# Attention scores of 64 rows for two heads at once, rope sums on VectorE, in a gated cross-attention and feed-forward kernel

**Profile.** One profiled execution on the slowest core, in us unless ns is written; L12 is line 12 of the kernel. 1 busy time (PEld: TensorE's weight loads), 2 busy tenths in 40 slices (PEclk: granted clock), 3 DMA queues, 4 the chain that ended last, 5 costly groups with the idle time before them and its releaser, 6 DMA issues.

```text
span 1129.9 us, 15651 instructions
## 1 busy us (share of the span) xinstructions
PE 1011.4 (90%) x4957; PEld 499.8 (44%) x4957; DVE 868.5 (77%) x1413; ACT 602.1 (53%) x989; POOL 139.8 (12%) x132
## 2 busy tenths in 40 slices
PE   3989999998999999999999999998002999999998
PEld 2545666664744444444444444443000444444443
DVE  6788879755788898877688889999899955445551
ACT  5466677756333233333899996766799322111220
POOL 1345565653000000000000000000000000000000
PEclk9989999999999999999999999999555999999999
DMA  9963979577676556668888862232996545444440
GB/s 280 281 145 80 232 170 207 151 167 144 192 189 181 164 179 192 183 225 248 258 304 289 299 235 112 111 148 114 249 362 223 187 186 186 161 161 155 144 160 37
DMA packets 197602, 217.26 MB, mean 192 GB/s; under 512 B 141234, under 2 KB 150706, under 8 KB 195378
## 3 DMA queue, kind: packets, MB, share of 16 engines
q1 hardware_dynamic: 196736, 216.57, 63.0%
q10 hardware_dynamic: 818, 0.13, 0.1%
HBM read 106.56 MB, written 76.55 MB: 162 GB/s over the span
## 4 chain that ended last, share of the span: by engine, by line
PE 85%; issue 8%; DVE 4%; ACT 1%; DMA 1%; POOL 0%; POOLq 0%; ACTq 0%; DVEq 0%
PE bank L1314 42%; PE bank L1387 19%; PE bank L1261 7%; PE bank L1232 6%; PE bank L1406 3%; PE bank L1249 2%; PE bank L1247 2%; PE bank L1325 1%; PE bank L1197 1%; PE bank L1202 1%; PE bank L1244 1%; DMA arena<-in_L_xattn_rms_scale 1%; DVE arena L397 0%; DVE arena L537 0%; ACT arena L985 0%
## 5 line engine op out<-in xcount | busy, mean ns | idle before, releaser
L1314 PE MATMUL bank<-arena 128*128 (+1 forms) x2232 | 481.9, 379 | 0.0
L1314 PEld LDWEIGHTS bank<-arena 128*128 128x128 f16 x2232 | 218.4, 98 | 263.1
L1387 PE MATMUL bank<-arena 128*128 128x512 f16 x1008 | 217.7, 379 | 0.0
L1113 ACT ACTIVATE arena<-bank,arena 128x512 f32<-128x512 f32 x180 | 124.7, 701 | 153.4 <-PE bank L1314 122.9
L1387 PEld LDWEIGHTS bank<-arena 128*128 128x128 f16 x1008 | 98.6, 98 | 118.9
L1178 ACT ACTIVATE arena<-arena 128x1024 int16<-128x1024 f32 x42 | 48.3, 1149 | 160.0 <-DMA arena<-up_scratch 130.7
L900 DVE SCALAR_TENSOR_TENSOR arena<-arena 128x1024 int16<-128x1024 int16 x47 | 60.2, 1280 | 73.7 <-ACT arena L1178 73.3
L1197 PE MATMUL bank<-arena 128*128 128x512 f16 (+1 forms) x45 | 14.9, 489 | 88.6 <-DVE arena L864 83.0
L1232 PE MATMUL bank<-arena 128*128 128x512 f16 x384 | 90.3, 387 | 3.4 <-DVE arena L537 3.4
L1261 PE MATMUL bank<-arena 128*128 128x512 f16 x384 | 87.6, 379 | 0.0
L1427 POOL PARTITION_ALL_REDUCE arena<-arena x6 | 3.6, 594 | 602.5 <-DVE arena L746 259.6
(11 more groups left out here) (205 smaller groups left out, 1277.3 us busy)
## 6 DMA issues: line engine op xcount, KB each, us to landing
arena<-up_scratch SPq DMA_DIRECT2D x84, 512.0 KB, 5.0
gate_scratch<-arena SPq DMA_DIRECT2D x48, 512.0 KB, 3.8
arena<-gate_scratch SPq DMA_DIRECT2D x48, 512.0 KB, 4.9
up_scratch<-arena SPq DMA_DIRECT2D x48, 512.0 KB, 3.6
h_scratch<-arena SPq DMA_DIRECT2D x8, 1024.0 KB, 5.4
arena<-h_scratch SPq DMA_DIRECT2D x8, 1024.0 KB, 4.9
arena<-in_x SPq DMA_DIRECT2D x7, 1024.0 KB, 10.9
out<-arena SPq DMA_DIRECT2D x7, 1024.0 KB, 4.4
```

The lines of the kernel that those rows point to most:

```text
L1113: nc.scalar.activation(STG[:, k % 3, o % 2, :], banks[o % MM][:, :], ACT.Copy, scale=(u_undo if up else g_undo)[:, o:o + 1]).then_inc(stg_ ...
L1314: last = nc.tensor.matmul(banks[o % MM][:, :], W[:, W_AT[o], a, k, :], XT[:, cx, x_part, k, :], start=i == 0, stop=i == 3 * KD - 1)
L1387: last = nc.tensor.matmul(banks[par * TPC + tt][:, :], part[:, par, o, tt * P:(tt + 1) * P], WD[:, o // KD, :, a, o % KD, :], start=i == 0 ...
```

**Starting point.**

| what | value |
|---|---|
| median of 3 runs | 1133.89 us (1132.9 to 1135.38) |
| the profiled execution | 1131.75 us, its span 1129.9 us |
| TensorE busy | 1011.4 us (90%) |
| VectorE busy | 868.5 us (77%) |
| ScalarE busy | 602.1 us (53%) |
| GpSimd busy | 139.8 us (12%) |
| chain that ended last | PE 85%, issue 8%, DVE 4% |

**Reference program.**

```python
def _apply_rope(x, positions, max_wavelength=10000.0):
    ...
    x1, x2 = jnp.split(x, 2, axis=-1)
    out = jnp.concatenate([x1 * cos - x2 * sin, x2 * cos + x1 * sin], axis=-1)
...
xn = _rmsnorm(x, rms_scale)
mn = _rmsnorm(mem_seq, rms_scale)
q = jnp.einsum('BTD,NDH->BTNH', xn, q_w)
kv = jnp.einsum('BSD,cKDH->cBSKH', mn, kv_w)
k, v = (kv[0], kv[1])
...
q = _apply_rope(q, q_pos) * HEAD_DIM ** (-0.5)
k = _apply_rope(k, k_pos)
...
logits = jnp.einsum('BTKGH,BSKH->BKGTS', q, k, preferred_element_type=jnp.float32)
masked = jnp.where(mem_mask[:, None, None, None, :], logits, MASK_FILL)
probs = jax.nn.softmax(masked, axis=-1).astype(x.dtype)
enc = jnp.einsum('BKGTS,BSKH->BTKGH', probs, v).reshape(B, T, NUM_HEADS, HEAD_DIM)
return jnp.einsum('BTNH,NHD->BTD', enc, out_w)
...
x = x + jnp.tanh(g_xattn[0]) * _L0_xattn_ref(_layernorm(x, axis=-1), ctx_1024, mask_BxS2_bk0, ...)
x = x + jnp.tanh(g_ffn[0]) * _L0_ffn_ref(_layernorm(x, axis=-1), L0_ffn_w_gate, L0_ffn_w_up, L0_ffn_w_down)
```

**Patch.**

- The query weights are ordered so that one projection makes the same half (first or second 64 elements) of two heads: head A in partitions 0 to 63, head B in 64 to 127.
- `rope` writes the cosine and sine products of both halves into a small buffer, and `rotate` makes the two sums of the rotation from it on VectorE, once for every two projections, in fp32.
- `scores` takes two tiles at once. Each product contracts 64 rows, alternately rows 0 to 63 (into one bank) and rows 64 to 127 (into another), four heads of two tiles in two banks. The mask is added by a 64-row product for each bank, the mask row spread over all partitions.
- `row_max` takes the maxima of two tiles in one instruction over two banks; the banks are dealt out anew.
- In setup, the order of exponentials, row loads, row statistics and the first weight load is another.
- At the end of the attention stage the products that keep TensorE running (30 instead of 8) stand ahead of the wait for the last residual, and the first feed-forward products start when the high parts of two row tiles have been turned; the Sqrt table is loaded earlier.

```diff
@@ -67,7 +67,8 @@
     es = ExitStack()
     with es:
         arena = es.enter_context(nc.sbuf_tensor("arena", [P, 207 * KB // 4], F32))
-        banks = [es.enter_context(nc.psum_tensor(f"bank{i}", [P, 512], F32)) for i in range(8)]
+        all_banks = es.enter_context(nc.psum_tensor("banks", [P, 8 * 512], F32))
+        banks = [all_banks[:, i * 512:(i + 1) * 512] for i in range(8)]
         def sem(name):
             return es.enter_context(nc.semaphore(name))
...
@@ -149,8 +150,8 @@
         RK = view(STATS + 6976, [2, HD // 2], F32)
         ONES = view(STATS + 7488, [P], BF16)
-        QCS = view(72 * KB, [2, 2, NH, CHUNK], F32)
-        QC, QS = QCS[:, 0], QCS[:, 1]
+        RQ = view(72 * KB, [2, NH // 2, 2, CHUNK], F32)
+        TQ = view(88 * KB, [2, 4, CHUNK], F32)
         XN = view(104 * KB, [2, D], F32)
         XN0 = view(112 * KB, [2, D], F32)
         XR = [view(at_kb * KB, [2, D], F16) for at_kb in (108, 110, 152, 154)]
...
@@ -190,7 +191,7 @@
         MU8 = view(a0, [BATCH, CTX], U8)
         RMS = view(a0 + 256, [KD], F32)
         ca = view(a0 + 288, [BATCH], F32)
-        NMX = view(a0 + 352, [2, NH], F32)
+        NMX = view(STATS + 7808, [2, 2, 4], F32)
         RSUM = view(a0 + 384, [2, NH], F32)
         RINV = view(a0 + 416, [2, NH], F32)
         v_pow, v_scale, v_undo = (view(a0 + 464 + 4 * i, [1], F32) for i in range(3))
...
@@ -228,9 +229,16 @@
             return v[:, bass.ds(n, 1)]
+        by_bank = all_banks[:, :].rearrange("p (b a c) -> p b a c", b=8, a=4)
+
+        def pair_of_banks(i):
+
+            first, second = pair_banks(i)
+            return by_bank[:, first:second + 1:second - first]
+
         bank4 = [b[:, :].rearrange("p (a c) -> p a c", a=4) for b in banks]
-        QB, LB, OB, SPARE = (0, 1), (2, 3, 4), (5, 6), 7
+        QB, OB, SPARE = (0, 1), (7, 6), 5
         MM = 6
         TURN_B = (4, 5, 6, 7)
...
@@ -467,7 +476,7 @@
                 HH = HD // 2
                 kcos, ksin = (RK[:, i].unsqueeze(1).broadcast_to([P, BATCH, HH]) for i in range(2))
                 k1, k2 = KVN[:, :, 0, 0:HH], KVN[:, :, 0, HH:]
-                r1, r2 = KR[:, :, 0:HH], KR[:, :, HH:]
+                r1, r2 = KR[:, :, 0:HH], KR2[:, :, 0:HH]
                 dve.wait_ge(ld_small, 16 * N_SMALL)
                 dve.wait_ge(asteps, AS["knv1"])
                 posted(nc.vector.tensor_tensor(r1, k1, kcos, ALU.mult))
...
@@ -478,8 +487,8 @@
                 posted(nc.vector.tensor_tensor(r1, r1, KM[:, 0], ALU.subtract))
                 posted(nc.vector.tensor_tensor(r2, r2, KM[:, 1], ALU.add))
                 dve.wait_ge(steps, n_steps[0])
-                posted(nc.vector.tensor_copy(KR2[:, :, 0:HH], r2))
-                posted(nc.vector.tensor_scalar(KR2[:, :, HH:], r1, -1.0, None, ALU.mult))
+                posted(nc.vector.tensor_copy(KR[:, :, HH:], r1))
+                posted(nc.vector.tensor_copy(KR2[:, :, HH:], r2))
                 marks["kr"] = n_steps[0]
             def out_edge():
...
@@ -511,11 +520,11 @@
                                                       VWP[:, b, 0, n, :], ALU.mult, ALU.subtract))
                 marks[f"vwl{b}{n}"] = n_steps[0]
-            def row_max(m):
-
-                dve.wait_ge(scores_ready, at(m))
-                dve.wait_ge(exp_ready, at(m - 2))
-                nc.vector.tensor_reduce(NMX[:, m % 2, :], bank4[score_bank(m)], axis=AX.X, op=ALU.max,
+            def row_max(i):
+
+                dve.wait_ge(scores_ready, at(2 * i + 1))
+                dve.wait_ge(exp_ready, at(2 * i - 3))
+                nc.vector.tensor_reduce(NMX[:, i % 2], pair_of_banks(i), axis=AX.X, op=ALU.max,
                                         negate=True).then_inc(max_ready, 1)
             def row_inverse(m):
...
@@ -533,9 +542,20 @@
                 dve.wait_ge(q_ready, at(h))
                 if n == 0:
                     dve.wait_ge(ld_tab[par], (c // 2 + 1) * 16)
+                dve.wait_ge(rot_ready, at(h // 2 - 2))
+                both = TQ[:, h // 2 % 2, 1:3, :] if n % 2 else TQ[:, h // 2 % 2, 0:4:3, :]
+                nc.vector.scalar_tensor_tensor(both, banks[QB[h % 2]][:, :].unsqueeze(1).broadcast_to([P, 2, CHUNK]),
+                                               q_undo, TAB[:, par], ALU.mult, ALU.mult).then_inc(roped, 1)
+
+            def rotate(g):
+
+                c, pr = divmod(g, 2)
+                dve.wait_ge(roped, at(2 * g + 1))
+                if pr == 0:
                     dve.wait_ge(scores_ready, at(c * TPC - TPC - 1))
-                nc.vector.scalar_tensor_tensor(QCS[:, :, par, n, :], banks[QB[h % 2]][:, :].unsqueeze(1).broadcast_to([P, 2, CHUNK]),
-                                               q_undo, TAB[:, par], ALU.mult, ALU.mult).then_inc(roped, 1)
+                t = TQ[:, g % 2]
+                nc.vector.tensor_tensor(RQ[:, c % 2, pr, 0, :], t[:, 0, :], t[:, 2, :], ALU.subtract)
+                nc.vector.tensor_tensor(RQ[:, c % 2, pr, 1, :], t[:, 1, :], t[:, 3, :], ALU.add).then_inc(rot_ready, 1)
             def residual(m):
...
@@ -586,44 +606,51 @@
             rope(0)
             rope_keys()
             rope(1)
+            rotate(0)
             out_edge()
             rope(2)
             x_stats(2 * TPC)
             x_stats(2 * TPC + 1)
             rope(3)
+            rotate(1)
             values_edge()
             row_max(0)
             values_scale()
             x_stats(2 * TPC + 2)
             x_stats(2 * TPC + 3)
-            x_rows(2 * TPC, 3 * TPC)
             values_low(0, 0)
             values_low(0, 1)
             row_inverse(0)
-            row_max(1)
+            x_rows(2 * TPC, 3 * TPC)
             rope(4)
             row_inverse(1)
             values_low(0, 2)
             rope(5)
+            rotate(2)
+            x_stats(3 * TPC)
+            x_stats(3 * TPC + 1)
             values_low(0, 3)
             rope(6)
-            for n in range(3 * TPC, 4 * TPC):
-                x_stats(n)
+            x_stats(3 * TPC + 2)
+            x_stats(3 * TPC + 3)
             x_rows(3 * TPC, 4 * TPC)
             for m in range(TILES):
                 for t in softmax_at(m):
-                    row_max(t)
-                if 0 < m < NH + 1:
-                    values_low(1, m - 1)
+                    if t % 2 == 0:
+                        row_max(t // 2)
                 if m > 1:
                     furthest(m - 2)
                 if m > 0:
                     residual(m - 1)
                 if m + HEAD_AHEAD < TILES:
                     rope(m + HEAD_AHEAD)
+                    if (m + HEAD_AHEAD) % 2:
+                        rotate((m + HEAD_AHEAD) // 2)
                 for t in softmax_at(m):
                     row_inverse(t)
+                if m < NH:
+                    values_low(1, m)
                 if m + 4 * TPC < TILES:
                     x_stats(m + 4 * TPC)
                     if m % TPC == TPC - 1:
...
@@ -957,7 +984,7 @@
             act.dma_start(RMS, rms_scale.rearrange("(k p) -> p k", p=P),
                           allow_slow_non_contiguous=True).then_inc(ld_rms, 16)
             act.dma_start(RK, rope_k).then_inc(ld_small, 16)
-            act.dma_start(MU8[0:1], mask.unsqueeze(0)).then_inc(ld_small, 16)
+            act.dma_start(MU8, mask.partition_broadcast(P)).then_inc(ld_small, 16)
             act.dma_start(ident, eye).then_inc(ld_eye, 16)
             act.wait_ge(ld_kv, 16)
             act.wait_ge(steps, marks["rms"])
...
@@ -997,13 +1024,18 @@
                 step(nc.scalar.activation(VWP[:, b, 0, n, :], banks[VWB[b][n]][:, :], ACT.Copy, scale=v_scale),
                      f"vwh{b}{n}")
+            def col4(v, n):
+
+                return v[:, n:n + 1]
+
             def exps(m):
-                act.wait_ge(max_ready, at(m))
+                act.wait_ge(max_ready, at(m // 2))
                 act.wait_ge(prl_ready, at(m - 2))
                 for n in range(NH):
-                    last = nc.scalar.activation(EX[:, m % 2, n, :], bank4[score_bank(m)][:, n, :], ACT.Exp,
-                                                bias=NMX[:, m % 2, n:n + 1], accum_out=RSUM[:, m % 2, n:n + 1])
+                    scored = bank4[pair_banks(m // 2)[n % 2]][:, m % 2 * 2 + n // 2, :]
+                    last = nc.scalar.activation(EX[:, m % 2, n, :], scored, ACT.Exp,
+                                                bias=col4(NMX[:, m // 2 % 2, n % 2], m % 2 * 2 + n // 2), accum_out=RSUM[:, m % 2, n:n + 1])
                 last.then_inc(exp_ready, 1)
             def probs_high(m):
...
@@ -1054,16 +1086,16 @@
             exps(0)
             values_high(0, 0)
             values_high(0, 1)
+            exps(1)
+            probs_high(0)
+            values_high(0, 2)
             act.wait_ge(steps, marks[f"row{2 * TPC}"])
             norm_row(2 * TPC)
             norm_row(2 * TPC + 1)
-            probs_high(0)
-            exps(1)
+            values_high(0, 3)
             norm_row(2 * TPC + 2)
-            values_high(0, 2)
```

(140 more changed lines are left out.)

**After the run.** New time over old: 1.0069, so slower.

The changed kernel took 1140.98 us (median of 6 runs, 1138.82 to 1142.41), the kernel before 1134.48 us (median of its 6 runs by then). The ratio is 1.0069, with a 95% interval of 1.0048 to 1.0090: slower by 0.7%, where 1119.5 us was forecast. The profiled execution took 1142.41 us.

The account below looks back on a forecast made before the run. The prediction took TensorE to bound the attention stage, with VectorE becoming the bound up to 226 us after the change. Gains of 8 + 5 + 1.5 = 14.5 us were to turn 1133.9 into 1119.5 us, range 1110 to 1130.

Parts of the forecast that it names:

- the products: Attention scores: 64-row products in alternating array halves run side by side, cutting a tile's scores from 2.00 to about 1.0 us.
- VectorE's work: Attention stage: 6.06 us a tile plus 0.70 for the added sum, less perhaps 0.1 for paired maxima, about 6.65 us.
- the pace made from it: Attention, 85 to 226 us: VectorE becomes the bound, 6.8 us a tile instead of 7.2, gaining 8 us over 19.6 tiles.
- TensorE's saving: Attention scores: about 1.0 us a tile, of which 8 us come through before 226 us and 5 us behind it.
- the hand-over: End of attention: TensorE's warm-up fills its 5.6 us wait for VectorE, worth about 1.5 us.
- setup: Reordered setup ahead of the attention tiles: counted as zero within 3 us.
- The other side: Attention scores: halves don't overlap while VectorE carries 22 us more, giving 1137 us; chance of slower 0.08.

**Why the prediction was wrong.**

**The main cause.** The two sums of the rotation, which the change puts on VectorE for each two heads, cost 16 to 22 us of the 24 us that they last in all (16 pairs of 1.51 us), and what TensorE saves pays back only a part. With the sums left out the changed kernel took 1119.2 us instead of 1141.0; with the sums alone added to the kernel before it took 1149.2 us instead of 1133.2. All the rest of the change, taken together, is a gain: from the kernel before to the changed kernel without sums 14 us, with the sums in both kernels 8 us by the medians.

**Right: the products.** The prediction said that the halves would run side by side and the scores fall from 2.0 to about 1.0 us a tile. They fell to 2.11 us for two tiles. With the products of one half issued ahead of those of the other, so that neighbours use the same rows, they took 3.33 us a pair instead of 1.88. The Trainium skill, "TensorEngine Tiling (Array Packing)", section Key Properties, says that different tiles of the array can load weights and multiply in parallel; this trace agrees, for fp32 and with its loads. The same section says that a change of the tiling mode drains the engine. Here the projection ahead of the scores takes 2.69 us from its start to theirs (152.25 to 154.94) instead of the 2.59 us of the kernel before, so 0.1 us more at the switch into 64 rows, too little to matter.

**Right: VectorE's work.** The prediction put that at 6.65 us a tile. From the last exponential of tile 4 to that of tile 24 the kernel before took 146.7 us (7.34 us a tile) and the changed kernel 156.6 us (7.83 us a tile); the third busy time in each window is VectorE's, before and then changed:

```profile
83.90:230.60 146.70, 146.70 (x832) 87.69 (x831) 122.02 (x267) 105.12 (x313) 86.96 (x76) 1.00 0.72 168
```

```profile
86.00:242.60 156.60, 137.83 (x842) 69.13 (x841) 136.15 (x278) 105.70 (x312) 88.28 (x76) 0.97 0.64 155
```

VectorE's 136.15 us make 6.81 us a tile.

**Wrong: the pace made from it.** The step that failed is "VectorE's 6.65 us of work plus some waiting make 6.8 us a tile". The waiting is 1.02 us a tile (7.83 less 6.81), not 0.15, so a forecast gain of 0.4 us a tile became a loss of 0.5. The forecast took the stage as a row of engines, where the fullest sets the pace, and read the 22 us in which VectorE idled between 85 and 226 us as room. But the engines form a loop, each in fixed order. A lap here is the time from the reciprocal of one tile's softmax sums on VectorE to that of the next tile. One lap in the changed kernel, lines of the timeline:

```profile
154.90 0.18 DVE L537 RECIPROCAL arena<-arena 128x4 f32<-128x4 f32 x1
...
155.15 1.04 POOL L1479 TENSOR_TENSOR arena<-arena 128x512 f32<-128x512 f32 x1 [0.92 <-DVE arena L537]
...
156.15 1.16 POOL L1503 TENSOR_TENSOR arena<-arena 128x512 f16<-128x512 f32 x1
...
156.23 0.63 ACT L1046 ACTIVATE arena<-arena 128x512 f16<-128x512 f32 x1 [0.35 <-POOL arena L1479]
...
157.27 1.04 POOL L1496 TENSOR_TENSOR arena<-arena 128x512 f32<-128x512 f16 x1
...
158.35 0.63 ACT L1064 ACTIVATE arena<-arena 128x512 f16<-128x512 f32 x1 [1.49 <-POOL arena L1496]
158.89 0.80 ACT L1012 ACTIVATE arena<-arena 128x512 f32<-128x512 f32 x1
...
159.72 0.63 ACT L1017 ACTIVATE arena<-arena 128x512 f16<-128x512 f32 x1
160.26 0.35 ACT L1037 ACTIVATE arena<-banks,arena 128x128 f32<-128x128 f32 x1
...
161.54 0.21 ACT L1037 ACTIVATION_READ_ACCUMULATOR arena<-banks,arena 128x1 f32 x1
...
161.78 0.17 DVE L534 TENSOR_SCALAR arena<-arena 128x4 f32<-128x4 f32 x1 [3.68 <-ACT arena L1037]
161.99 0.18 DVE L537 RECIPROCAL arena<-arena 128x4 f32<-128x4 f32 x1
```

The reciprocal frees GpSimd's scaling (L1479), that frees ScalarE's high parts (L1046), a gate weight takes GpSimd and ScalarE (L1496, L1064), then comes the next row's normalisation (L1012, L1017), then the exponentials (L1037), and only then the next reciprocal: 7.09 us for a lap, of which VectorE idles 3.68, as the next instruction in its list waits. There are no sums in this lap. In other laps VectorE's own list is the long one (weight quantisation, statistics), and then the others wait: the lap from 128.34 to 141.25 us lasts 12.91 us, and VectorE is busy for 12.0 of them. Each lap takes about the longer of the two ways, and the sum of those is more than either mean.

The kernel without the sums shows what they cost lap by lap. Of the 20 laps from tile 4 to tile 24, the ten without sums last the same in both kernels, within 0.01 us. Of the ten with sums, six are 1.3 to 1.4 us longer than without them: the whole length of two sums (0.69 and 0.68 us). The two in which VectorE without sums waited longest for the exponentials cost nothing, and two with shorter waits 0.6 and 0.8 us. Together that is 9.4 us. One lap of the first kind, without sums (9.43 us) and with them (10.77 us):

```profile
176.27 0.18 DVE L537 RECIPROCAL arena<-arena 128x4 f32<-128x4 f32 x1
...
185.70 0.18 DVE L537 RECIPROCAL arena<-arena 128x4 f32<-128x4 f32 x1
```

```profile
194.26 0.18 DVE L537 RECIPROCAL arena<-arena 128x4 f32<-128x4 f32 x1
...
205.03 0.18 DVE L537 RECIPROCAL arena<-arena 128x4 f32<-128x4 f32 x1
```

Two laps later, again without and with sums: both last 7.1 us, and the sums only shorten VectorE's wait from 3.11 to 1.20 us.

```profile
192.79 0.18 DVE L537 RECIPROCAL arena<-arena 128x4 f32<-128x4 f32 x1
...
199.67 0.17 DVE L534 TENSOR_SCALAR arena<-arena 128x4 f32<-128x4 f32 x1 [3.11 <-ACT arena L1033]
199.87 0.18 DVE L537 RECIPROCAL arena<-arena 128x4 f32<-128x4 f32 x1
```

```profile
212.12 0.18 DVE L537 RECIPROCAL arena<-arena 128x4 f32<-128x4 f32 x1
...
219.01 0.17 DVE L534 TENSOR_SCALAR arena<-arena 128x4 f32<-128x4 f32 x1 [1.20 <-ACT arena L1037]
219.21 0.18 DVE L537 RECIPROCAL arena<-arena 128x4 f32<-128x4 f32 x1
```

So the room on VectorE was real in two laps of ten, and the sums stand mostly in the laps that had none. The other 12 us of their cost fall earlier: the first reciprocal comes 5.7 us later than without them (51.20 instead of 45.49 us), tile 4's 11.8 us later (90.85 instead of 79.04). What they hold up there was not taken apart.

That the way over GpSimd and ScalarE sets the laps in which VectorE waits is seen where GpSimd's scaling was cut from 1.10 to 0.29 us: the lap of 7.09 us shown above lasts 6.28 us there. The changed kernel as a whole fell by 9 us to 1131.9, while the kernel before stayed at 1132.4; but the larger part of that is VectorE's own time, which over the 20 tiles fell from 136.15 to 131.22 us, as its instructions no longer met so much of GpSimd's work. The chain of waits from 90 to 230 us shows the change too (by line, before and then changed):

```profile
by line: PE bank L1232 36.9%; PE bank L1261 35.5%; PE bank L1249 12.1%; PE bank L1247 12.1%; PE bank L1244 2.9%; PE bank L1217 0.6%
```

```profile
by line: issue 17.7%; DVE arena L547 9.5%; ACT arena L1037 7.5%; DVE arena L563 5.3%; POOL arena L1479 5.2%; DVE arena L569 4.9%; POOL arena L1503 4.8%; DVE arena L600 4.3%; DVE arena L558 4.1%; DVE arena L406 4.0%; POOL arena L1496 3.6%; A
```

Before, it was TensorE's products alone; now it runs from engine to engine, and 17.7% of it is issue between them.

**Wrong: TensorE's saving.** Of about 1 us a tile, 8 us were to come through from 85 to 226 us and 5 us from 226 to 270. With the sums the 20 tiles lost 9.9 us, and from tile 24's exponentials to the first row tile turned for the feed-forward passes the changed kernel gained 2.0 us, where 6.5 were forecast with the hand-over. Even without the sums, tiles 4 to 24 took 144.0 us instead of 146.7, a gain of 2.7 us where TensorE saved some 20. TensorE had been full, but the loop stood close behind it. The gain of the kernel without sums came elsewhere: of the 11.5 us by which it reached the feed-forward passes earlier, 6.0 us lie ahead of tile 4's exponentials and 2.8 us behind tile 24's. How much of the 6.0 us is the other order of setup, and how much the shorter scores, no run separated.

**Right by luck: setup.** It was counted as zero within 3 us, and tile 4's exponentials came 2.1 us later (86.0 instead of 83.9 us). But that is 6.0 us gained by the rest of the change and 8.1 us lost by the sums, and the forecast had neither.

**Missed: TensorE's clock behind its waits.** After a wait of 3.85 us the granted clock was 0.58 in the mean from 138 to 142 us, near the lower of its two levels (1.2 of 2.4 GHz), and the 12 products of a projection took 4.32 instead of 2.75 us:

```profile
138.12 4.32 PE L1266 MATMUL banks<-arena 128*128 128x512 f16 x12 [3.85 <-DMA arena<-arena]
```

```profile
138.00:142.00 4.00, 3.88 (x11) 1.46 (x12) 3.93 (x9) 2.84 (x11) 0.50 (x1) 0.58 0.09 13
```

How much of the whole time this costs was not separated from the waits themselves.

**Half right: the hand-over.** The warm-up of TensorE, moved into the wait for the last residual, was to be worth 1.5 us, an amount that no row gave. From the end of the last output product to the first turned row it is 7.0 us (287.58 to 294.59) instead of 9.0 (275.61 to 284.58). But the last output product itself waited 3.02 us for its probabilities and ran 4.13 instead of 2.75 us, so that from the last exponential to the first turned row 20.7 us went by, against 18.9.

**The other side.** Slower was given a chance of 0.08, for halves that don't overlap; the kernel became slower although they overlap.

**What to carry to other kernels.**

Where an engine is 100% busy, ask what the next lap would take without it: follow one tile from an engine's result back to the same engine's next one, with all that stands between in each in-order list, and compare that with the pace. An idle fifth on an engine is room only in the laps in which it waits: there two sums cost nothing as long as the wait was longer than they were, and in the laps where VectorE's own list was the long one they cost their whole length. So look at the laps one by one before you lay work on such an engine, and lay it where the wait is. Work moved from a full engine to one at 80% should be tried alone first, as an addition to the old kernel: here that addition cost 16 us, against 14 us that all the rest of the change was worth.

**What the runs showed of the hardware.**

- Sixty-four-row fp32 products of the two halves of the array, issued in turn, run in pairs with their stationary loads: 32 instructions in 1.88 us, where 16 full-height ones took 1.78. Issued half by half, the same 32 take 3.33 us.
- An fp32 sum of 512 elements with two operands in the arena takes 0.69 us on VectorE, but can take 1.65 us beside a GpSimd operation, which is stretched too (1.66 us, against 1.15 at its next turn):

```profile
152.57 1.66 POOL L1473 TENSOR_TENSOR arena<-arena 128x512 f16<-128x512 f32 x1 [0.99 <-ACT arena L1017]
```

```profile
153.13 1.65 DVE L558 TENSOR_TENSOR arena<-arena 128x512 f32<-128x512 f32 x1
```

  In the changed kernel this is rare: of the 12 second sums between 85 and 262 us one lasts so long (764 ns in the mean, 684 in the median), so it isn't the main cause. With the sums moved behind the reciprocal, where GpSimd's scaling starts, all 12 last 1.53 us, and that kernel is 7 us slower. The Trainium skill, "GPSIMD Engine Reference", section Specifications, names contention with VectorE instructions that have two SBUF inputs; these two lines agree.
